# The low part of a weight's half piece in two GpSimd operations of 256 columns instead of one of 512

**Profile.** The page is one execution under the profiler, slowest core; times in us unless marked ns, Lnnn a source line. Parts: engine busy times, 40 slices in busy tenths (PEclk is TensorE's granted clock), DMA queues, the critical chain, the costliest instruction groups (busy, mean ns, idle before and its releaser), DMA issues.

```text
span 397.0 us, 9145 instructions; the slowest of 8 cores (394.8 to 397.0 us)
## 1 busy us (share of the span) xinstructions
PE 378.5 (95%) x3172; PEld 318.0 (80%) x3172; DVE 262.4 (66%) x1029; ACT 229.9 (58%) x762; POOL 241.1 (61%) x221
## 2 busy tenths in 40 slices
PE   7799999799998998999999999989999999999996
PEld 6456796588887987798898889877879998888885
DVE  4887638798989788746444645676783699971202
ACT  2687619999888968659526648657674441111100
POOL 2496965889765638878415437787778755950000
PEclk9999988999999999999999999999999999999999
DMA  7814364132501001543301001130411133400002
GB/s 212 245 30 105 109 142 124 55 105 64 152 2 54 2 2 54 157 137 107 107 0 55 2 2 54 54 107 2 82 54 54 54 107 106 140 21 1 0 9 98
DMA packets 9661, 29.51 MB, mean 74 GB/s; under 512 B 1168, under 2 KB 1552, under 8 KB 9616
## 3 DMA queue, kind: packets, MB, share of 16 engines
q1 hardware_dynamic: 9472, 28.91, 25.0%
q10 hardware_dynamic: 144, 0.02, 0.0%
HBM read 27.87 MB, written 1.05 MB: 73 GB/s over the span
## 4 chain that ended last, share of the span: by engine, by line
PE 80%; DVE 6%; POOL 6%; issue 4%; ACT 3%; DVEq 0%; ACTq 0%; POOLq 0%
PE t_mm L72 15%; PE t_mm L74 14%; PE t_mm L73 14%; PE t_mm L856 9%; PE t_sc L846 4%; PE t_o L866 4%; POOL t_probs L1333 3%; PE t_sc L72 3%; PE t_sc L74 3%; PE t_sc L73 3%; PE t_o L900 3%; POOL w_lo L165 3%; ACT t_probs L1033 2%; PE t_mm L780 2%; DVE t_masked L1176 1%
## 5 line engine op out<-in xcount | busy, mean ns | idle before, releaser
L1333 POOL TENSOR_TENSOR t_probs<-t_probs,t_recip 128x512 f32<-128x512 f32 x96 | 103.2, 1079 | 63.0 <-DVE t_recip L1183 62.5
L165 POOL TENSOR_TENSOR w_lo<-stage,w_hi 128x512 fp32r<-128x512 f32 x74 | 100.6, 1379 | 23.9 <-DVE w_hi L158 17.4
L1033 ACT ACTIVATE t_probs<-t_masked,t_neg_max 128x128 f32<-128x128 f32 (+1 forms) x256 | 106.1, 419 | 6.8 <-DVE t_neg_max L1176 4.4
L1176 DVE CUSTOM_DVE_ANT_0 t_masked<-t_sc,mask 128x128 f32<-128x128 f32 (+1 forms) x256 | 67.3, 318 | 7.8 <-issue 7.7
L72 PE MATMUL t_mm<-turned_hi,w_hi 128*128 128x256 f32 x240 | 71.1, 296 | 1.4 <-DVE turned_lo L1122 1.4
L74 PE MATMUL t_mm<-turned_hi,w_lo 128*128 128x256 f32 x240 | 68.1, 284 | 0.0
L73 PE MATMUL t_mm<-turned_lo,w_hi 128*128 128x256 f32 x240 | 68.0, 284 | 0.0
L856 PE MATMUL t_mm<-identity,t_probs 128*128 128x128 f32 x384 | 58.4, 279 | 6.2 <-POOL t_probs L1333 4.9
L856 PEld LDWEIGHTS t_mm<-identity,t_probs 128*128 128x128 f32 x384 | 43.5, 141 | 19.5 <-POOL t_probs L1333 10.4
L1017 ACT ACTIVATE t_probsT<-t_mm 128x512 f32<-128x512 f32 x62 | 36.8, 594 | 33.0 <-PE t_mm L856 32.0
L1033 ACT ACTIVATION_READ_ACCUMULATOR t_probs<-t_masked,t_neg_max 128x1 f32 x256 | 48.8, 191 | 0.0
(11 more groups left out here) (168 smaller groups left out, 785.4 us busy)
## 6 DMA issues: line engine op xcount, KB each, us to landing
stage<-in_weights SPq DMA_DIRECT2D x37, 512.0 KB, 3.7
stage<-in_ctxT SPq DMA_DIRECT2D x4, 512.0 KB, 4.0
t_rows<-in_rows SPq DMA_DIRECT2D x2, 768.0 KB, 5.9
l_c_sb<-in_ctx SPq DMA_DIRECT2D x4, 256.0 KB, 6.6
x_cur<-in_x SPq DMA_DIRECT2D x4, 256.0 KB, 7.0
t_r<-in_ctx SPq DMA_DIRECT2D x2, 512.0 KB, 6.6
out<-t_probsT SPq DMA_DIRECT2D x3, 256.0 KB, 2.1
t_r<-in_rows SPq DMA_DIRECT2D x1, 512.0 KB, 7.7
```

The source lines that it names most:

```text
L165: pool.tensor_tensor(lo, source(self.stage(n)), as_f32(hi), ALU.subtract).then_inc(self.lo_done, 1)
L1033: last = act.activation(probs[:, t % RING, cols], masked[:, t % RING, cols], ACT.Exp, scale=-1.0, bias=neg_max[:, t % RING, n:n + 1], accu ...
L1176: last = dve.tensor_tensor_reduce(out=masked[:, t % RING, cols], in0=sc[t % TOGETHER][:, cols], in1=mask, scale=-1.0, scalar=-MASKED, op0= ...
L1333: pool.tensor_tensor(p, p, recip[:, t % RING, 0:H].unsqueeze(2).to_broadcast([P, H, BANK // H]), ALU.mult).then_inc(scaled, 1)
```

**Old kernel.**

| | before |
|---|---|
| time, median of 3 runs | 397.61 us |
| span of the profiled execution, slowest core | 397.0 us (the 8 cores: 394.8 to 397.0) |
| TensorE (PE) busy | 378.5 us, 95% |
| VectorE (DVE) busy | 262.4 us, 66% |
| GpSimd (POOL) busy | 241.1 us, 61%, 221 instructions |
| ScalarE (ACT) busy | 229.9 us, 58% |
| TensorE's waits for GpSimd's `t_probs` | 4.9 us in 9 waits |
| GpSimd's share of the chain that ended last | 6%, half of it `w_lo` |
| granted TensorE clock, mean of the profiled core | 0.993 of full speed |

**Computes.**

```python
x = L0(x, ctx, ...)       # attention over the 512 columns, 128 channels
x = L1(x, ctx, mask, ...) # q, k, v = x @ Wq + bq, ctx @ Wk + bk, ctx @ Wv + bv; softmax; @ Wo + bo; + x; layer norm
x = L2(x, ctx, mask, ...) # x + tanh(gate) * (attention(x, layer_norm(ctx)) @ Wo.T)
x = L3(ctx, x, mask, ...) # attention, @ out_w + out_b + residual, rmsnorm,
                          # gelu(out @ mlp_w1 + mlp_b1) @ mlp_w2 + mlp_b2, + residual
```

**Change tried.** In `make_lo` the subtraction over 512 columns becomes two over 256 columns each. The wait stands before the first, and the semaphore is raised by the second. Order, buffers and all other engines stay as they are. `PIECE` is 1024.

```diff
         pool.wait_ge(self.hi_done[by], before + cut + 1)
-        pool.tensor_tensor(lo, source(self.stage(n)), as_f32(hi), ALU.subtract).then_inc(self.lo_done, 1)
+        pool.tensor_tensor(lo[:, 0:PIECE // 4], source(self.stage(n))[:, 0:PIECE // 4], as_f32(hi[:, 0:PIECE // 4]), ALU.subtract)
+        pool.tensor_tensor(lo[:, PIECE // 4:], source(self.stage(n))[:, PIECE // 4:], as_f32(hi[:, PIECE // 4:]), ALU.subtract).then_inc(self.lo_done, 1)
```

**Predicted.** TensorE, busy 378.5 of 397.0 us, was taken as the bound. 1.4 us later, perhaps some tenths for new waits, less 0.2 us back from VectorE's casts, led to 398.8 us, range 397.5 to 401.0 us.

**Effect.** Slower: a run takes 0.99% more time than it did.

The kernel with the change takes 401.25 us, the median of 4 runs (400.89 to 402.62), against 397.65 us before (397.58 to 397.91, 4 runs). The ratio is 1.0099, with a 95% interval of 1.0087 to 1.0112: slower by 1.0%, or 3.6 us. The direction is the forecast one, and the time lies 0.25 us above the range of 397.5 to 401.0 us.

What follows compares the result with a forecast made beforehand.

Steps and rivals of the forecast that it cites:

- GpSimd gets about 16 us more work: On GpSimd, busy 241.1 us: 82 added operations at an estimated fixed cost of 0.2 us each make about 16 us more.
- Most of the work is hidden: GpSimd's added work costs time only where w_lo stands in front of a t_probs that TensorE then waits for.
- the last stage: From 315 to 397 us: GpSimd stops at 357 us and TensorE does not wait for it, so added work is hidden.
- The sum of 1.4 us: Seven w_lo ahead of t_probs that TensorE waits for, at 0.2 us each, make the kernel 1.4 us later.
- the four stretches: Chain stretches at 74, 101, 151 and 287 us, with seven w_lo in them ahead of t_probs.
- 0.2 us come back: VectorE's w_hi casts at 151.06 and 152.68 us may get through sooner beside shorter GpSimd operations: 0.2 us back.
- the other side: Chain's DVE steps: if VectorE stands until GpSimd's operation ends, halving gives back more: about 396.7 us; faster by over 0.2%: 0.10.

**Why the direction was right and the time outside the range.**

The main cause: two GpSimd operations of 256 columns hold GpSimd 0.14 us longer than one of 512 (1.39 us against 1.25 from start to start), and at a few places several of these stand in a row in front of work that TensorE waits for, directly or through VectorE. At two of them the small delay also brings the starts of a VectorE instruction and a GpSimd operation within some hundredths of a microsecond, and VectorE's instruction then takes about twice its time. On a core with full clock in both traces the three steps are 0.5 us up to 127 us, 0.97 us between 148 and 179 us and 0.76 us between 253 and 267 us: 2.2 us, and its span grew by 2.3 us (394.8 to 397.1). The metric takes the slowest of eight cores, which became 3.6 us later. The last 1.4 us or so come from single cores that lose more: at half clock behind a lengthened wait, by a VectorE instruction that stands over 3 us, or by a load that comes late.

- **GpSimd gets about 16 us more work, 0.2 us for each added operation.** Right as a sum: 15.1 us measured (241.1 to 256.2). It is a mean of 0.14 us undisturbed and up to 0.60 us where VectorE works beside the pair. The Trainium skill, "GPSIMD Engine Reference", section 3.1, gives about 2.6 cycles for an element of a two-input operation on an engine at 1.2 GHz; an estimate from that is 1.11 us for 512 columns and 0.55 us for 256. The trace agrees: from 256 to 512 columns an operation grows by 0.55 us (0.70 to 1.25), which leaves about 0.14 us of either as its fixed part.
- **Most of the work is hidden: only what stands before a `t_probs` that TensorE waits for counts.** Right that most is hidden: with only 16 of the 82 half pieces in two operations the kernel took 400.48 us, 2.9 us above the kernel before, where their number would give 0.7 us. With the other 66 the cores where nothing else happened fell only 0.5 us behind. In the last stage GpSimd's extra work cost nothing, as forecast: GpSimd's operation at 309 us started 2.3 us late, and TensorE's last start was 2.31 us late too. Too narrow in what counts: GpSimd's root for a norm, and VectorE's work behind it, count as well.
- **The sum of 1.4 us: seven `w_lo` in the four stretches that the chain of the one profiled core showed.** This is the step that failed. It took the places from one core's old chain, priced each added operation with one mean, and let the delay end at GpSimd. The place at 253 us, with four low parts in a row, wasn't in it, since `t_probs` came nearly in time there before: TensorE's wait behind it was 0.54 us and is 1.29 us now. The row itself costs 0.56 us there; the norm's root comes that much late, VectorE's instruction behind the root then meets GpSimd's next `t_probs` and takes 1.52 us instead of 0.75, and 0.76 us remain after what VectorE had to spare. With only the four halves of that place in two operations, each of the six cores with full clock showed this step (0.74 to 0.86 us), and nothing earlier. The place at 151 us was counted with two `w_lo`, 0.4 us; between 148 and 179 us the cores lost 0.97 us where VectorE's instruction for `x_cur` at 162 us took 1.30 us instead of 0.75, which is on half of them, and 0.55 us on the others. The places at 74 and 287 us, which were counted, left nothing on that core. In place of 1.4 us it was 2.2 us.
- **0.2 us come back because VectorE's casts stop for a shorter time.** The casts did get shorter (882 to 694 ns mean, 33.2 to 25.8 us in all), and no gain from it is seen: the typical core lost 2.2 us and no step of it goes back. Nor did the other side come, in which VectorE gains more than GpSimd loses, at 396.7 us. Its mechanism, VectorE standing while GpSimd works, is there, but it worked the other way: VectorE's two instructions behind a norm's root took 1.30 and 1.52 us instead of 0.75.
- **Left out: what a longer wait sets off on single cores.** The range had no term for it, and its upper end of 401.0 us lay too low for that. The kernel with the change except at six early halves took 402.77 us. On one of its cores TensorE was busy 1.66 us of the 3.40 us in front of 269.70 us; in the 3.40 us behind it the granted clock was 0.51, that is the 1.2 GHz level of the two, and 48 matmuls ran. With identity matmuls put into the wait it was busy 2.78 us, the clock behind was 1.00, 58 ran, and the kernel took 401.07 us: 1.7 us less. In the kernel without them the three cores that ran at half clock there lost 1.6 us more than the other five. The same matmuls, with ten more at earlier places, in the kernel before leave it at 397.85 to 398.25 us. The Trainium skill, "TensorE: Matmul & The Clock Gate", Part 1, says that a gate passes half of the pulses to an array that has been idle and all of them to one that is busy. The trace agrees in direction; here the clock fell behind a stretch in which TensorE had not been idle throughout.
- **The VectorE instruction at 75 us, left out too.** With only four halves of the pieces behind 75 us in two operations, the two cores on which VectorE stood 3.33 and 3.36 us lost 1.3 us there and the others 0.3; the kernel took 399.15 us, against 397.91 (ratio 1.0018, interval 1.0001 to 1.0036, so the time alone says little). In the profiled execution of the change it stood 3.56 us on the slowest core. Taking it away alone brought nothing (402.77 us, of which 0.5 to 0.6 us lie outside the cores' spans; half clock marked the slowest core); keeping the clock up alone, with identity matmuls in seven waits of the change, brought nothing either (402.22 and 403.25 us), and there VectorE stood 3.57 us on the two slowest cores of the profiled execution.

The slowest core of the profiled execution of the change ended 2.3 us behind the core with full clock. 0.65 us of that it had at 18 us already, 1.75 us it lost between 61 and 79 us, where its load of the second context came late, its clock was half and VectorE stood, and 0.1 us it made good. Half clock at 73 us cost nothing on three other cores, so it isn't the half clock as such that counts but where it falls.

What stays open: the load of the second context is issued about 1 us later in the change (55.24 against 54.18 us on one core), and on some cores GpSimd's `t_probs` at 67 us starts 0.7 to 1.9 us late; why on some cores and not on others was not found. All seven cores on which VectorE stood over 3 us had this late start, but not every core with it had VectorE stand. With clock and VectorE both out of the way the slowest core lay 0.6 to 1.7 us above the median core, and in the kernel before 0.3 to 1.9 us. So part of the distance from the typical to the slowest core is there without the change, and how the last 1.4 us are shared over the executions was not settled.

**What to carry to other kernels.**

Before you price an added operation, look for the places where several of them stand in a row in front of a consumer that now comes just in time; the old chain shows only the places that are already late, and on one core. Follow the delay past GpSimd: where VectorE and GpSimd begin within some tenths of a microsecond of each other, a small shift can change which of the two stands. And end a measured stretch behind the next shared operation, not at its start, or a collision that only moved is counted as a cost. On eight cores the time is the slowest core's: compare all cores of both traces, first one with full clock in both, then see what marks the slow ones. A wait of TensorE that becomes a microsecond longer may cost that microsecond and 1.6 us more at half clock, and a few matmuls put into it show whether it does.

**What the runs showed of the hardware.**

**Like waits had unlike clocks behind them.** Stretches of the kernel after, core 2 (which ended at 398.7 us) and core 4 (397.0 us); the columns are the stretch in us, its length, the busy us and instructions of PE, PEld, DVE, ACT and POOL, granted clock, DMA share, GB/s:

```profile
265.00:268.00 3.00, 1.35 (x10) 0.87 (x10) 2.79 (x18) 2.47 (x9) 2.17 (x3) 1.00 0.00 0
268.00:272.00 4.00, 4.00 (x53) 2.64 (x53) 1.71 (x12) 2.56 (x10) 2.23 (x3) 0.61 0.00 0
```

```profile
265.00:268.00 3.00, 1.38 (x11) 0.86 (x9) 2.51 (x16) 2.47 (x10) 2.45 (x3) 1.00 0.00 0
268.00:272.00 4.00, 4.00 (x60) 3.10 (x59) 2.80 (x14) 3.93 (x15) 2.71 (x3) 1.00 0.01 2
```

TensorE was busy 1.35 and 1.38 of 3 us on the two, with the same waits, and the clock behind was 0.61 on one and 1.00 on the other. Between 267 and 274 us core 2 lost 1.6 us and core 4 nothing. From such rows it can't be said ahead which core it will hit, only that the risk is there.

**A few hundredths of a microsecond decided whether VectorE or GpSimd stood.** The kernel after at 162 us, core 6 and then core 4:

```profile
161.83 1.30 DVE L1241 SCALAR_TENSOR_TENSOR x_cur<-x_cur,t_rstd,t_rows 128x512 f32<-128x512 f32 x1
161.86 0.73 POOL L165 TENSOR_TENSOR w_lo<-stage,w_hi 128x256 fp32r<-128x256 f32 x1 [0.85 <-ACT w_hi L156]
```

```profile
162.03 0.75 DVE L1241 SCALAR_TENSOR_TENSOR x_cur<-x_cur,t_rstd,t_rows 128x512 f32<-128x512 f32 x1
162.09 1.28 POOL L165 TENSOR_TENSOR w_lo<-stage,w_hi 128x256 fp32r<-128x256 f32 x1 [0.89 <-ACT w_hi L156]
```

Where GpSimd's start is recorded 0.03 to 0.05 us after VectorE's, VectorE's instruction is the long one (cores 0, 1, 6 and 7: 1.30 to 1.32 us, and TensorE waits 1.7 us for `x_cur`); where it is 0.05 to 0.06 us after, GpSimd's is (cores 2 to 5, and TensorE waits 1.1 us). Before, the distance was 0.31 to 0.34 us on all eight cores and the wait 0.8 to 0.9. With whole low parts and a memset of 128 columns behind each it was 0.01 to 0.03 us on six cores and 0.05 to 0.06 on two: on the six VectorE took 1.83 to 1.85 us, TensorE waited 2.2 us, and its clock was half behind that.

**VectorE can stand over several GpSimd operations in a row.** The timeline of the kernel after on core 7 (the slowest):

```profile
74.91 1.05 POOL L1334 TENSOR_TENSOR t_probs<-t_probs,t_recip 128x512 f32<-128x512 f32 x1
...
75.32 3.56 DVE L1262 SCALAR_TENSOR_TENSOR t_r<-t_r,t_c_mv 128x512 f32<-128x512 f32 x1
...
75.91 0.73 POOL L165 TENSOR_TENSOR w_lo<-stage,w_hi 128x256 fp32r<-128x256 f32 x1
...
76.61 0.73 POOL L166 TENSOR_TENSOR w_lo<-stage,w_hi 128x256 fp32r<-128x256 f32 x1
...
77.30 1.03 POOL L1334 TENSOR_TENSOR t_probs<-t_probs,t_recip 128x512 f32<-128x512 f32 x1
```

and on core 6:

```profile
73.95 1.03 POOL L1334 TENSOR_TENSOR t_probs<-t_probs,t_recip 128x512 f32<-128x512 f32 x1
...
74.67 0.86 DVE L1262 SCALAR_TENSOR_TENSOR t_r<-t_r,t_c_mv 128x512 f32<-128x512 f32 x1
...
74.95 1.18 POOL L165 TENSOR_TENSOR w_lo<-stage,w_hi 128x256 fp32r<-128x256 f32 x1
```

The same instruction, 0.41 us into `t_probs` on core 7, lasts 3.56 us, until the fourth GpSimd operation has ended at 78.33 us; 0.72 us into it on core 6 it lasts 0.86 us, and it is GpSimd's next operation that is longer (1.18 in place of 0.73 us). In other kernels, cores that began at 0.41 us had 1.17 to 1.20 us, so the phase alone doesn't decide it, and what does was not found. With these six halves whole it took 0.74 to 0.78 us on every core. The Trainium skill, "SBUF — State Buffer", section "Who interferes with whom", says that a VectorE instruction with two SBUF inputs contends with a GpSimd instruction that reads SBUF, and in its summary that the second to issue blocks fully until the first has finished. The trace agrees that the two don't share; but by that sentence of the Trainium skill VectorE would have gone on at 75.96 us, when `t_probs` had ended, and the measured instruction ended only at 78.88 us, after three more operations of GpSimd.

**An added operation that is shorter can cost more.** A memset of 128 columns behind each whole low part lengthens a row of four with its `t_probs` by 0.41 us (6.70 to 7.11), the split by 0.56 (6.70 to 7.26). The cores with full clock ended 0.7 us before that of the change (396.3 and 396.4 against 397.1 us), and yet the kernel took 403.48 us, 2.2 us more than the change: on six of its eight cores TensorE waited 1.1 us longer for `x_cur` at 162 us and ran at half clock behind it. The order of two variants on a core with full clock was thus not their order in time.
